# GpSimd's low parts, bias additions and one rstd at other slots of an attention and mixing pipeline

## The diff under test

Only numbers of the tables move. The last number of an entry is the slot in which all engines but TensorE take it up. The bias additions go from slots 1 and 3 to 0 and 1; the spread of the heads' norm (VectorE's variance, GpSimd's rstd and offset) from slot 39 to 40, two phases ahead of its use; the low parts of a plain element from 6, 9, 12, 15 to 8, 12, 13, 16. The entries stand for all engines alike. The tables of the causal elements keep their low parts.

```diff
@@ -71,7 +71,7 @@
 
 
 FINISH = (
-    ("bias_input", 0, (), 1), ("bias_input", 1, (), 3),
+    ("bias_input", 0, (), 0), ("bias_input", 1, (), 1),
     ("turn_attended", 0, (13,), 14), ("turn_attended", 1, (14,), 15),
     ("project_out", 0, (18, 19), 20), ("moments", 0, (), 21),
     ("project_out", 1, (21, 22), 23), ("moments", 1, (), 23), ("spread", 0, (), 24),
@@ -82,7 +82,7 @@
     ("mix", 0, (58, 59), 60), ("mix", 1, (61, 62), 63),
 )
 PREPARE = (
-    ("moments", 0, (), 37 - SLOTS), ("moments", 1, (), 38 - SLOTS), ("spread", 0, (), 39 - SLOTS),
+    ("moments", 0, (), 37 - SLOTS), ("moments", 1, (), 38 - SLOTS), ("spread", 0, (), 40 - SLOTS),
     ("normalize", 0, (), 43 - SLOTS), ("normalize", 1, (), 45 - SLOTS),
     ("normalize", 2, (), 47 - SLOTS), ("normalize", 3, (), 49 - SLOTS),
     ("turn_normed", 0, (50 - SLOTS,), 51 - SLOTS), ("turn_normed", 1, (54 - SLOTS,), 55 - SLOTS),
@@ -90,10 +90,10 @@
     ("values", 0, (26, 27), 28), ("values", 1, (43, 45), 46),
 )
 PREPARE_PLAIN = PREPARE + (
-    ("high_k", 0, (), 3), ("rest_k", 0, (), 4), ("middle_k", 0, (), 5), ("low_k", 0, (), 6),
-    ("high_k", 1, (), 6), ("rest_k", 1, (), 7), ("middle_k", 1, (), 8), ("low_k", 1, (), 9),
-    ("high_q", 0, (), 8), ("rest_q", 0, (), 10), ("middle_q", 0, (), 11), ("low_q", 0, (), 12),
-    ("high_q", 1, (), 12), ("rest_q", 1, (), 13), ("middle_q", 1, (), 14), ("low_q", 1, (), 15),
+    ("high_k", 0, (), 3), ("rest_k", 0, (), 4), ("middle_k", 0, (), 5), ("low_k", 0, (), 8),
+    ("high_k", 1, (), 6), ("rest_k", 1, (), 7), ("middle_k", 1, (), 8), ("low_k", 1, (), 12),
+    ("high_q", 0, (), 8), ("rest_q", 0, (), 10), ("middle_q", 0, (), 11), ("low_q", 0, (), 13),
+    ("high_q", 1, (), 12), ("rest_q", 1, (), 13), ("middle_q", 1, (), 14), ("low_q", 1, (), 16),
 )
 PREPARE_CAUSAL = PREPARE + (
     ("products_k", 0, (), 4), ("products_k", 1, (), 4), ("products_k", 2, (), 7), ("products_k", 3, (), 7),
```

## The computation

```python
def attention(x, causal):                  # per element; 16 heads of 16
    q, k, v = heads(norm(x) @ Wqkv.T)      # plain: + bias; causal: rotary on q, k
    s = q @ k.T / 4
    if causal: s = where(tril, s, -1e9)
    return softmax(s) @ v @ Wo.T           # plain: + bias

def mixing(x):                             # tree of depth 8
    gate = sigmoid(norm(x) @ Wq.T @ routers.T)        # 255 nodes
    leaf = product of gate or 1 - gate over each of the 256 paths
    return leaf @ leaf_values @ Wout.T + b

for layer in (plain attention, mixing, causal attention, mixing):
    x = x + layer(layernorm(x))
```

## Baseline

| what | value |
|---|---|
| median of 3 runs | 1150.76 us (1148.07 to 1151.64) |
| the profiled execution | 1149.56 us, its span 1147.8 us |
| TensorE matmuls busy | 1076.4 us (94%) |
| VectorE busy | 894.6 us (78%) |
| ScalarE busy | 754.5 us (66%) |
| GpSimd busy | 307.8 us (27%) |
| mean granted clock | 0.988 |

### One profiled run, no edit

How to read it: one execution, slowest core, us unless ns; L and a number is a source line. 1 busy time by engine, 2 the same in 40 slices (tenths; PEclk the granted TensorE clock), 3 DMA queues, 4 the chain that set the end, 5 groups by cost and what they waited for, 6 DMA issues and landing times.

```text
span 1147.8 us, 18934 instructions
## 1 busy us (share of the span) xinstructions
PE 1076.4 (94%) x6160; PEld 541.9 (47%) x6160; DVE 894.6 (78%) x2494; ACT 754.5 (66%) x1549; POOL 307.8 (27%) x339
## 2 busy tenths in 40 slices
PE   5899999999999999999999999999999898988986
PEld 3323444544445445554455545454444554544544
DVE  4987787888868897687977988788886878887834
ACT  3477777667776578756777667765776666666562
POOL 3011111014213150322403152131514436272210
PEclk9999999999999999999999999999999999999989
DMA  8150502402215131421306023051311304031001
GB/s 242 48 129 19 129 19 55 94 19 87 80 31 120 35 108 41 106 62 38 110 20 148 20 71 96 20 129 38 102 47 50 110 28 129 20 95 54 20 19 37
DMA packets 79650, 81.09 MB, mean 71 GB/s; under 512 B 12833, under 2 KB 68545, under 8 KB 79553
## 3 DMA queue, kind: packets, MB, share of 16 engines
q1 hardware_dynamic: 79488, 79.86, 25.7%
q0 software_dynamic: 64, 0.03, 0.0%
HBM read 20.84 MB, written 8.39 MB: 25 GB/s over the span
## 4 chain that ended last, share of the span: by engine, by line
PE 64%; DVE 21%; ACT 5%; issue 3%; SPq 3%; POOL 2%; DMA 2%; POOLq 0%; DVEq 0%; ACTq 0%
PE ps_work L1278 14%; PE ps_out L1187 13%; PE ps_max L1141 12%; PE ps_key L1163 12%; PE ps_work L1306 8%; DVE neg_max L895 8%; PE ps_work L1243 3%; DVE scratch L1052 3%; DVE scratch L1055 2%; ACT probs L774 2%; SPq L519 2%; DVE ps_max L891 2%; DVE scratch L1082 2%; PE ps_work L1197 1%; ACT turned_block L795 1%
## 5 line engine op out<-in xcount | busy, mean ns | idle before, releaser
L774 ACT ACTIVATE probs<-ps_key 128x512 f32<-128x512 f32 (+3 forms) x1024 | 515.4, 520 | 313.0 <-PE ps_key L1163 308.2
L895 DVE TENSOR_REDUCE neg_max<-ps_max 128x1 bf16<-128x512 f32 x512 | 337.1, 686 | 81.6 <-PE ps_max L1141 79.9
L1141 PE MATMUL ps_max<-k_stack,q_stack 96*128 96x512 bf16 (+3 forms) x1024 | 349.5, 346 | 31.1 <-DVE neg_max L895 13.2
L1163 PE MATMUL ps_key<-q_stack,k_stack 97*128 97x512 bf16 (+3 forms) x1024 | 348.7, 344 | 14.6 <-ACT probs L774 10.0
L891 DVE CUSTOM_DVE_ANT_0 ps_max<-ps_max,mask_b 128x128 f32<-128x128 f32 (+3 forms) x512 | 247.3, 504 | 103.6 <-PE ps_max L1141 101.2
L1187 PE MATMUL ps_out<-probs,v_ones 128*32 128x512 f32 (+3 forms) x2048 | 234.7, 530 | 0.6 <-POOL probs L669 0.6
L1141 PEld LDWEIGHTS ps_max<-k_stack,q_stack 96*128 96x128 bf16 x1024 | 99.3, 97 | 286.1 <-DVE neg_max L895 109.9
L669 POOL TENSOR_SCALAR_AFFINE_SELECT probs<-probs 128x512 f32<-128x512 f32 x128 | 82.6, 645 | 399.6 <-ACT probs L774 399.0
L1163 PEld LDWEIGHTS ps_key<-q_stack,k_stack 97*128 97x128 bf16 x1024 | 100.7, 98 | 138.3 <-ACT probs L774 88.5
L1187 PEld LDWEIGHTS ps_out<-probs,v_ones 128*32 128x32 f32 x2048 | 40.5, 108 | 73.9 <-issue 64.0
L891 DVE DVE_READ_ACCUMULATOR2_ANT neg_max<- 128x1 bf16 x512 | 73.4, 143 | 0.0
(11 more groups left out here) (90 smaller groups left out, 1262.3 us busy)
## 6 DMA issues: line engine op xcount, KB each, us to landing
k_stack<-k_part SPq DMA_DIRECT2D x108, 128.0 KB, 2.4
q_stack<-q_part SPq DMA_DIRECT2D x108, 128.0 KB, 2.6
k_stack<-k_part SPq DMA_DIRECT2D x42, 256.0 KB
q_stack<-q_part SPq DMA_DIRECT2D x42, 256.0 KB
x_in<-in_x SPq DMA_DIRECT2D x8, 512.0 KB, 4.3
q_stack<-shift_rows SPq DMA_DIRECT2D x256, 1.0 KB, 1.7
x_again<-in_x SPq DMA_DIRECT2D x8, 512.0 KB, 4.1
spill<-x_plain SPq DMA_DIRECT2D x8, 512.0 KB, 2.9
```

Of the source, the lines that this page charges most:

```text
L774: act.activation(probs[step % RING][:, j, q0:T], ps_key[slot % 2][:, 0:T - q0], ACT.Exp, scale=SCALE).then_inc(on["exp_done"], 1)
L895: dve.tensor_reduce(out=dst, in_=src, axis=AX_X, op=ALU.max, negate=True)\
L1141: pe.matmul(dst[:, 0:keys], q_stack[n % 2][0:SPLIT_ROWS, h, P * qt:P * qt + P], k_stack[n % 2][0:SPLIT_ROWS, h, 0:keys], start=True, stop= ...
L1163: pe.matmul(ps_key[slot % 2][:, 0:T - q0], k_stack[n % 2][0:STACK_ROWS, h, P * kb:P * kb + P], q_stack[n % 2][0:STACK_ROWS, h, q0:T], star ...
```

## Measured

New time over old: 1.0069, so slower.

The kernel with the change took 1158.63 us (1157.35 to 1161.57, 5 runs) against 1150.45 us (5 runs): ratio 1.0069, 95% interval 1.005 to 1.0087. It is slower by some 8 us, and outside the range. The profiled execution took 1157.35 us, its span was 1155.6 us, 7.8 us more than before.

What follows compares the result with a forecast made beforehand. It took TensorE as nearly full where the change acts (94% of the span), with VectorE full and setting the end behind the tanh stall. 1150.8 less some 1.5 us gave 1149.2 us, range 1144.5 to 1153.

Steps and rivals of the forecast that it cites:

- the term for GpSimd's new order: TensorE's value matmuls waited for a select in 5 places, 2.5 us in all, overlapped; counted as 0 to 0.5 us gain.
- the later key stacks: Key stacks leave some 3 us later, behind a low part awaiting one more select, but are needed many slots later: 0.
- The second bias addition comes ahead of one select: Part of GpSimd's new order, along with two low parts per plain element passing one select; together 0 to 0.5 us.
- ScalarE's tanh no longer waits 9.4 us for an rstd that it doesn't read: Gate tanh of slot 40: heads' rstd now counted behind it, so waits of 9.4 us in 13 places should vanish.
- That is worth 1 to 2 us, as VectorE sets the end behind it: VectorE is full behind the tanh stall and mostly absorbs ScalarE's gain; 1 to 2 us of the 9.4 us taken.
- The strongest way to slower: Spread before slot 41's maximum, which feeds the next scores: 0.8 us in half of 14 phases, 5 us, 1156 us; slower 0.10.

## Looking back

### Why the prediction was wrong

The forecast was 1149.2 us, no change or slightly faster; measured were 1158.63 us against 1150.45. The step that failed is the term for GpSimd's new order, put at a gain of 0 to 0.5 us: it was a loss of some 8 us. (1150.8 less 1.5 is 1149.3, and 0.8 us in 7 phases is 5.6 us, not 5; neither changes anything.)

**The main cause.** GpSimd's moved instructions ran at the same time as VectorE's float32 instructions with two SBUF inputs, on the path that sets the end, and VectorE's took about twice as long. Two entries do it. The second bias addition, freed from the select of slot 3 of a causal phase, runs right behind the first one in the phase before, among VectorE's leaves: a leaf (a product of gates and probabilities) of 512 columns took 1.44 us in place of 0.68, and five phases lost 4.7 us together. The second low part of k, now behind the select of slot 11, pushed the first low part of q onto VectorE's rest of q: 1.36 us in place of 0.69, and four phases lost 2.5 us. With both entries put back and the others left moved the kernel took 1151.33 us, ratio 0.9999 (0.9982 to 1.0016) to the kernel before. With the second addition left where the change has it but cut from 256 to 16 columns per tile (which leaves the bias of the others out), and the low part put back, it took 1148.71 us, ratio 0.9974, against 1159.74 us, ratio 1.0067, with the full addition. So it is the overlap, not the order, that costs.

Point by point:

- *TensorE hardly waits for selects, so GpSimd's new order is worth 0 to 0.5 us, and the later key stacks 0.* This step failed. The wait for selects did stay at 2.5 us, and no matmul waited for a key stack before or after, but GpSimd was weighed only by who waits for its results. The price of the order was in the durations of VectorE, which never shows as a wait for GpSimd. The sign was there to be read: in the trace before, VectorE's leaf of 256 columns beside the first bias addition took 1.49 us, more than twice the 0.68 us of the leaf of 512 columns.
- *The second bias addition comes ahead of one select.* True, but its place in time was not worked out. Without that select GpSimd has nothing to wait for but the reload of x, so it did not move by two slots but by some 22 us, from 606 us in phase 8 to 584 us in phase 7. The collision it left behind (a rest of k of 1.28 us) was off the path that sets the end, which ran over TensorE there; the one it found was on it.
- *ScalarE's tanh no longer waits 9.4 us for an rstd that it doesn't read.* Right: the waits are gone.
- *That is worth 1 to 2 us, as VectorE sets the end behind it.* That VectorE absorbs it held; of the 1 to 2 us nothing was seen, and over 1.4 us is excluded: with the spread (the variance, rstd and offset of the heads' norm) alone moved the kernel took 1152.55 us, ratio 1.0007 (0.9988 to 1.0025). In the trace of the whole change VectorE's chain at slots 41 and 42 of phase 8 has the distances that it had before, to 0.01 us.
- *The strongest way to slower: the spread in front of the maximum of slot 41 delays the scores, 1156 us.* Slower was right and the cause wrong: the run with the spread alone moved, ratio 1.0007 with 1.0025 at most, shows no cost that can be measured. That 1156 us lies near the measured time is luck.

**What stays open.** With the second low part of k alone put back the four losses of 0.63 us vanished from the trace, but the time was 1159.74 us, against 1158.63 and 1159.66 for the whole change. In the one trace of it more stretches at the low TensorE clock took the gain back. With the bias addition already put back the same low part was worth 3.55 us (1154.88 against 1151.33). The ratios (1.0067, 1.0041 to 1.0092, against 1.0069 and 1.0071) don't exclude the expected saving of 2.5 us, so the share of this entry in the total is shown by the marks of the traces and not by the time of this kernel. Whether the clock always answers so was not tried.

### What to carry to other kernels

Before moving work of GpSimd, write down the time at which it will really run, not its slot: a queue that loses a wait may run far ahead. Then look at what VectorE does there. Where VectorE sets the end and has two SBUF inputs, GpSimd's work belongs beside its PSUM reads or in its idle time; compare the durations of equal VectorE instructions with and without GpSimd beside them (in the kernel before, maxima that read PSUM 686 and 684 ns, subtractions with two SBUF inputs 1583 and 685 ns), since the lists of waits don't show it.

### What the runs showed that was not expected

- A small instruction can lose much: VectorE's leaf of 128 columns takes 0.28 us and took 1.35 us beside a bias addition, and a tensor_scalar on 4 columns took 0.61 in place of 0.16 us beside a select of 0.66 us. The Trainium skill's page "SBUF — State Buffer", section "Summary: rules for kernel authors", says that the second one to issue is blocked until the first finishes, if VectorE's has two SBUF inputs and GpSimd's reads SBUF. By that rule a short leaf that comes late loses the rest of a 1.27 us addition, and the trace agrees for the leaf, which has two SBUF inputs.
- GpSimd loses too: the two additions took 2.92 and 3.11 us in the two traces of the change, where they took 2.54 us at the same place in the kernel with the second low part of k put back.
- The two losses don't add up in the medians: 3.55 and 8.41 us alone, 7.3 or 8.33 us together, though the difference is little more than the noise. TensorE's granted clock fell to half for 3.4 or 6.8 us at a time in all kernels, in one case right after 4.5 us in which TensorE had been busy for 3.03.
